# Cross-attention and FFN on one core: the opening of the first block in another order

## The edit

- Wq is loaded in four column quarters (one per group of heads) and no longer in four row quarters. Only quarter 0 is loaded ahead of the context and of Wk's first quarter; quarter 1 follows these, quarters 2 and 3 follow the mask.
- ScalarE rounds quarter 0, then the four x tiles, then the other quarters. VectorE subtracts only quarter 0 (before: all four); GpSimd subtracts quarters 1 to 3, after the mask bias.
- The reciprocal roots of the first block are made in two halves, each of two tiles, and tiles 0 and 1 are normalised once the first half is there.
- VectorE's statistics of the next block's four tiles move from ahead of the first maxima to slots 1 and 2, behind the maxima of slots 0 to 3. GpSimd's roots for them move to slot 3, and the normalising of tiles 0 and 1 from slots 1 and 3 to slots 4 and 5.
- In the first block the turns of x tiles 0 and 1 move from slots 2 and 5 to 5 and 6, K group 1 from slot 0 to slot 1, and the statistics of tile 0 of the block after the next from slot 5 to 8.
- 44 warm-up transpositions instead of 52.

```diff
--- before.py
+++ after.py
@@ -54,7 +54,7 @@
 PANELS = MC // 2
 FB = NB // 2
 HALF_K = KC // 2
-WARM_UP = 52
+WARM_UP = 44
 LAG = 3
 DEPTH = 8
 EPS = 1e-5
@@ -75,7 +75,7 @@
     8: [("q", 3, 1, 2)], 9: [("q", 3, 2, 4)], 12: [("q0", 0, 0, 1)], 13: [("q0", 0, 1, 4)],
 }
 X_SLOTS = {2: 0, 5: 1, 8: 2, 10: 3}
-X_FIRST = {2: 0, 5: 1, 8: 2, 9: 3}
+X_FIRST = {5: 0, 6: 1, 8: 2, 9: 3}
 X_LAST = {2: 0, 5: 1, 6: 2, 8: 3}
 
 
@@ -88,16 +88,19 @@
 PV_SLOTS = {3: 3, 7: 0, 11: 1, 15: 2}
 STATS_SLOTS = {5: 0, 9: 1, 13: 2, 14: 3}
 STATS_LAST = {5: 0, 7: 1, 9: 2, 11: 3}
+STATS_FIRST = {8: 0, 9: 1, 13: 2, 14: 3}
 RSTD_SLOT, RSTD_LAST = 15, 11
 APPLY_SLOTS = {1: 0, 3: 1, 6: 2, 7: 3}
 APPLY_LAST = {1: 0, 3: 1, 5: 2, 7: 3}
+APPLY_FIRST = {4: 0, 5: 1, 6: 2, 7: 3}
+COUNT_FIRST = {1: (0, 1), 2: (2, 3)}
 BIAS_SLOTS = {1: 0, 5: 1, 9: 2, 12: 3}
 BIAS_LAST = {1: 0, 5: 1, 9: 2, 10: 3}
 
 READS = {0: (0, 1), 1: (2,), 2: (3,), 3: ()}
 READS_FIRST = {0: (0, 1, 2, 3), 1: (), 2: (), 3: ()}
 
-KV_STEPS = {0: ("k", 1, 0, 4), 2: ("k", 2, 0, 4), 5: ("v", 0, 0, 2), 6: ("v", 0, 2, 4), 10: ("k", 3, 0, 4),
+KV_STEPS = {1: ("k", 1, 0, 4), 2: ("k", 2, 0, 4), 5: ("v", 0, 0, 2), 6: ("v", 0, 2, 4), 10: ("k", 3, 0, 4),
             11: ("v", 1, 0, 1), 14: ("v", 1, 1, 4)}
 WO_SLOTS = {6 + n: n for n in range(2 * KC)}
 PANEL_0_POOL = {6: ("s", 0), 7: ("s", 2), 9: ("lo", 0), 11: ("lo", 1), 13: ("lo", 2), 14: ("lo", 3)}
@@ -366,7 +369,7 @@
         stored = [sem(f"stored{t}") for t in range(2 * TILES)]
         in_mask = [sem(f"in_mask{b}") for b in range(B)]
         in_k, in_wk, in_v, in_bv, in_wo = sem("in_k"), sem("in_wk"), sem("in_v"), sem("in_bv"), sem("in_wo")
-        in_wq = [sem(f"in_wq{k}") for k in range(KC)]
+        in_wq = [sem(f"in_wq{c}") for c in range(KC)]
         in_rows, in_cols = sem("in_rows"), sem("in_cols")
         in_a = [sem(f"in_a{r}") for r in range(2)]
         in_w2 = sem("in_w2")
@@ -393,7 +396,7 @@
 
         k_ready = sem("k_ready")
         v_ready = sem("v_ready")
-        wq_ready = sem("wq_ready")
+        wq_first, wq_ready = sem("wq_first"), sem("wq_ready")
         maxed = sem("maxed")
         inverted = sem("inverted")
         q_out, o_out = sem("q_out"), sem("o_out")
@@ -419,6 +422,7 @@
         scaled = sem("scaled")
         eps_added = sem("eps_added")
         rstd_ready = sem("rstd_ready")
+        eps_first, rstd_first = sem("eps_first"), sem("rstd_first")
         biased = sem("biased")
         wo_step = sem("wo_step")
         turned_raw = sem("turned_raw")
@@ -461,11 +465,17 @@
 
             for t in range(TILES):
                 sp.dma_start(xn[:, t, :], x_v[0, 0, t]).then_inc(in_x[t], 16)
-            for k in range(KC):
-                sp.dma_start(wq_raw[:, k, :], wqT[k * P:(k + 1) * P, :]).then_inc(in_wq[k], 16)
+            def load_wq(c):
+                own = slice(c * P, (c + 1) * P)
+                sp.dma_start(wq_raw[:, :, own], rows(wqT)[:, :, own]).then_inc(in_wq[c], 16)
+
+            load_wq(0)
             sp.dma_start(ctx_raw[:], rows(ctxT)).then_inc(in_k, 16)
             sp.dma_start(wk_raw[:, :, :P], rows(wkT)[:, :, :P]).then_inc(in_k, 16)
+            load_wq(1)
             sp.dma_start(mask_sb[:, 0], mask_v[0, 0]).then_inc(in_mask[0], 16)
+            load_wq(2)
+            load_wq(3)
 
             for t in range(TILES):
                 sp.wait_ge(x_done, t + 1)
@@ -506,7 +516,7 @@
                     sp.dma_start(mask_sb[:, 1 - b], mask_v[1 - b, blk.i + b]).then_inc(in_mask[1 - b], 16)
                 if blk.before_last():
 
-                    sp.wait_ge(wq_ready, KC)
+                    sp.wait_ge(wq_ready, KC - 1)
                     sp.wait_ge(wo_step, 2 * KC)
                     sp.wait_ge(v_ready, B)
                     load_a(0)
@@ -738,8 +748,8 @@
 
                 tok = slice(0, P)
                 pe.wait_ge(x_hi_done, TILES)
+                pe.wait_ge(wq_first, 1)
                 for k in range(KC):
-                    pe.wait_ge(wq_ready, k + 1)
                     pe.matmul(dst[:, :], wq_hi[:, k, tok], xT_hi[0][:, k, :], start=(k == 0), stop=False)
                     pe.matmul(dst[:, :], wq_lo[:, k, tok], xT_hi[0][:, k, :], start=False, stop=False)
                 pe.wait_ge(x_out, TILES)
@@ -771,6 +781,8 @@
                         pe.wait_ge(x_out, blk.x_no(TILES - 1) + 1)
                     if blk.first and (kind, k0) == ("q0", 0):
                         pe.wait_ge(k_ready, GROUPS)
+                    if blk.first and kind == "q" and k0 == 0:
+                        pe.wait_ge(wq_ready, which)
                     if blk.first and (kind, which, k0) == ("q", 2, 0):
                         pe.wait_ge(k_ready, 3)
                     if blk.first and (kind, which, k0) == ("q", 3, 0):
@@ -801,7 +813,7 @@
                         turn(blk, u)
                     if u in blk.x_slots():
                         t = blk.x_slots()[u]
-                        if blk.first and u == min(X_SLOTS):
+                        if blk.first and u == min(X_FIRST):
                             pe.wait_ge(k_ready, 2)
                         x_turn(ring(blk, "x", t), t, blk.x_no(t) + 1)
                     if blk.pv(u):
@@ -929,11 +941,16 @@
                 wait(act, scored, units)
                 act.activation(qT[:, c % 2, :], src[:, :], ACT.Identity, bias=bq_col[:, c:c + 1]).then_inc(q_out, 1)
 
-            for k in range(KC):
-                act.wait_ge(in_wq[k], 16)
-                act.activation(wq_hi[:, k, :], wq_raw[:, k, :], ACT.Copy).then_inc(wq_hi_done, 1)
+            def wq_hi_out(c):
+                own = slice(c * P, (c + 1) * P)
+                act.wait_ge(in_wq[c], 16)
+                act.activation(wq_hi[:, :, own], wq_raw[:, :, own], ACT.Copy).then_inc(wq_hi_done, 1)
+
+            wq_hi_out(0)
             for t in range(TILES):
                 x_hi(t, X_BANK[t], t, 0)
+            for c in range(1, KC):
+                wq_hi_out(c)
             act.wait_ge(in_cols, 48)
             q_copy(0, JOB_BANK[0], 0, 0)
 
@@ -1149,7 +1166,7 @@
                 dve.bn_aggr(mean_var[:, t, :], stats[:, t, :]).then_inc(meaned, 1)
 
             def normalise(t, ready):
-                dve.wait_ge(rstd_ready, ready)
+                wait(dve, rstd_ready, ready)
                 dve.tensor_scalar(xn[:, t, :], xn[:, t, :], mean_var[:, t, 0:1], rstd[:, t:t + 1],
                                   ALU.subtract, ALU.mult).then_inc(normed, 1)
 
@@ -1218,23 +1235,16 @@
                 dve.tensor_scalar(kT[:, c], K_BANK[c][:, 0:B * KEYS].rearrange("p (b k) -> p b k", b=B),
                                   bk_col[:, c:c + 1], float(DK) ** -0.5, ALU.add, ALU.mult).then_inc(k_ready, 1)
 
-            def wq_lo_out(k):
-                dve.wait_ge(wq_hi_done, k + 1)
-                dve.tensor_tensor(wq_lo[:, k, :], wq_raw[:, k, :], wq_hi[:, k, :].bitcast(F32),
-                                  ALU.subtract).then_inc(wq_ready, 1)
-
-            wq_lo_out(0)
-            wq_lo_out(1)
             for t in range(TILES):
-                normalise(t, 1)
-            wq_lo_out(2)
-            wq_lo_out(3)
+                if t < TILES // 2:
+                    dve.wait_ge(rstd_first, 1)
+                normalise(t, int(t >= TILES // 2))
+            dve.wait_ge(wq_hi_done, 1)
+            dve.tensor_tensor(wq_lo[:, :, :P], wq_raw[:, :, :P], wq_hi[:, :, :P].bitcast(F32),
+                              ALU.subtract).then_inc(wq_first, 1)
             for t in range(TILES):
                 x_lo(t, X_BANK[t], t, 0)
             k_out(0)
-            for t in range(TILES):
-                count(t, 32)
-                mean(TILES + t, t)
 
             def v_out(b):
                 if b == 0:
@@ -1289,16 +1299,20 @@
                         late(*blk.unit(u - 1))
                     for ahead in (READS_FIRST if blk.first and c == 0 else READS)[j]:
                         read_scores(blk, 4 * c + ahead)
-                    stats_of = (STATS_LAST if blk.last else STATS_SLOTS).get(u)
+                    stats_of = (STATS_FIRST if blk.first else STATS_LAST if blk.last else STATS_SLOTS).get(u)
                     if stats_of is not None:
                         count(stats_of, blk.at(16, 48))
                     if blk.last and u == LAST_SLOTS - 1:
                         operand_lo_out(0, 0)
                     if not (blk.first and u == 0):
                         invert(*blk.unit(u - 1))
+                    if blk.first:
+                        for t in COUNT_FIRST.get(u, ()):
+                            count(t, 32)
+                            mean(TILES + t, t)
                     if stats_of is not None:
                         mean(blk.at(TILES, 2 * TILES + stats_of), stats_of)
-                    tile = (APPLY_LAST if blk.last else APPLY_SLOTS).get(u)
+                    tile = (APPLY_FIRST if blk.first else APPLY_LAST if blk.last else APPLY_SLOTS).get(u)
                     if tile is not None:
                         normalise(tile, blk.at(1, 2))
```

(19 more changed lines are left out.)

## What the kernel has to compute

```
x = x + attention(layernorm(x), ctx, mask; Wq, bq, Wk, bk, Wv, bv, Wo, bo)   # x: 2 x 2048 x 512, ctx: 2 x 128 x 512
    qh, kh, vh = heads(q @ Wq.T + bq), heads(ctx @ Wk.T + bk), heads(ctx @ Wv.T + bv)   # 16 heads of 32
    weights = softmax(where(mask == 0, -1e9, qh @ kh.T / sqrt(32)))
    out = (weights @ vh) @ Wo.T + bo
x = x + relu(layernorm(x) @ W1 + b1) @ W2 + b2                                # inner width 2048
layernorm: (x - mean) / sqrt(var + 1e-5), over the last axis
```

## The kernel as it stood

| what | value |
|---|---|
| time, median of 3 | 1029.85 us (1029.53 to 1030.59) |
| the profiled execution's own time | 1029.84 us |
| its span | 1028.1 us |
| TensorE busy | 1015.2 us, 99% of the span |
| VectorE busy | 733.5 us, 71% |
| ScalarE busy | 582.0 us, 57% |
| GpSimd busy | 648.3 us, 63% |
| TensorE's share of the chain that ended last | 94% |

### One profiled run, no edit

One profiled execution on the slowest core, in us unless ns is written; L12 is line 12 of the kernel. 1 busy time (PEld: TensorE's weight loads), 2 busy tenths in 40 slices (PEclk: granted clock), 3 DMA queues, 4 the chain that ended last, 5 costly groups with the idle time before them and its releaser, 6 DMA issues.

```text
span 1028.1 us, 19017 instructions
## 1 busy us (share of the span) xinstructions
PE 1015.2 (99%) x5796; PEld 814.5 (79%) x5796; DVE 733.5 (71%) x2074; ACT 582.0 (57%) x1617; POOL 648.3 (63%) x582
## 2 busy tenths in 40 slices
PE   8999999999999999999999999999999999999998
PEld 7677777777777688888888888888888888888887
DVE  7778888788788977466787566687746668546554
ACT  4788988888999743443644343454344364433431
POOL 2576566575787877566577657487756658665630
PEclk9999999999999999999999999999999999999999
DMA  9213222232333351212072221136121206121102
GB/s 302 99 32 89 83 89 93 73 101 80 118 90 98 113 185 41 83 42 82 21 246 68 68 91 42 42 122 209 41 83 42 78 26 210 58 73 50 41 21 82
DMA packets 78546, 92.69 MB, mean 90 GB/s; under 512 B 5360, under 2 KB 43760, under 8 KB 78448
## 3 DMA queue, kind: packets, MB, share of 16 engines
q1 hardware_dynamic: 78016, 91.51, 28.0%
q10 hardware_dynamic: 432, 0.01, 0.0%
HBM read 74.72 MB, written 16.78 MB: 89 GB/s over the span
## 4 chain that ended last, share of the span: by engine, by line
PE 94%; DVE 2%; POOL 1%; issue 1%; ACT 1%; DMA 0%; SPq 0%; DVEq 0%; ACTq 0%
PE bank L609 27%; PE bank L611 26%; PE bank L610 26%; PE bank L667 5%; PE bank L656 3%; PE bank L680 3%; PE bank L635 3%; PE bank L692 1%; POOL sc L1485 1%; PE bank L704 1%; DMA wq_raw<-in_wqT 0%; POOL res L1472 0%; ACT sc L922 0%; DVE sc L1280 0%; DVE oT_hi L1204 0%
## 5 line engine op out<-in xcount | busy, mean ns | idle before, releaser
L1335 DVE TENSOR_TENSOR res<-bank,res 128x512 f32<-128x512 f32 x256 | 175.5, 688 | 156.9 <-PE bank L611 153.8
L1485 POOL TENSOR_TENSOR sc<-sc,row_inv 128x512 f32<-128x512 f32 x128 | 138.8, 1088 | 108.5 <-DVE row_inv L1269 108.1
L1007 ACT ACTIVATE part<-bank,b_col 128x512 f32<-128x512 f32 x128 | 88.0, 688 | 205.5 <-PE bank L611 205.4
L922 ACT ACTIVATE sc<-sc,neg_max 128x128 f32<-128x128 f32 x512 | 198.2, 392 | 9.9 <-DVE neg_max L1280 9.9
L609 PE MATMUL bank<-w_hi,h_lo 128*128 128x512 f32 x512 | 199.6, 390 | 0.1
L611 PE MATMUL bank<-w_hi,h_hi 128*128 128x512 f32 x512 | 199.3, 389 | 0.0
L610 PE MATMUL bank<-w_lo,h_hi 128*128 128x512 f32 x512 | 199.2, 389 | 0.0
L609 PE MATMUL bank<-op_hi,a_lo 128*128 128x512 f32 x448 | 176.8, 395 | 0.1
L611 PE MATMUL bank<-op_hi,a_hi 128*128 128x512 f32 x448 | 174.6, 390 | 0.0
L610 PE MATMUL bank<-op_lo,a_hi 128*128 128x512 f32 x448 | 174.4, 389 | 0.0
L1021 ACT ACTIVATE h_hi<-part 128x512 fp32r<-128x512 f32 x128 | 81.0, 632 | 141.8 <-DVE part L1312 139.1
(11 more groups left out here) (85 smaller groups left out, 1841.3 us busy)
## 6 DMA issues: line engine op xcount, KB each, us to landing
a_raw<-in_w SPq DMA_DIRECT2D x64, 256.0 KB, 3.1
w_raw<-in_w SPq DMA_DIRECT2D x32, 512.0 KB, 3.5
xn<-in_x SPq DMA_DIRECT2D x32, 256.0 KB, 2.6
res<-in_x SPq DMA_DIRECT2D x32, 256.0 KB, 2.7
x_between<-res SPq DMA_DIRECT2D x32, 256.0 KB, 2.1
xn<-x_between SPq DMA_DIRECT2D x32, 256.0 KB, 3.4
res<-x_between SPq DMA_DIRECT2D x32, 256.0 KB, 4.2
out<-res SPq DMA_DIRECT2D x32, 256.0 KB, 2.4
```

The lines of the kernel that those rows point to most:

```text
L922: last = act.activation(sc[:, n, t, :], sc[:, n, t, :], ACT.Exp, bias=neg_max[:, n, t:t + 1], scale=-1.0, accum_out=row_sum[:, n, t:t + 1])
L1007: act.activation(part[k][:], UP_BANK[X][:, :], ACT.Relu if k == 3 else ACT.Identity, bias=b1_col[:, m:m + 1]).then_inc(lifted, 1)
L1335: dve.tensor_tensor(res_of(t), ACC_BANK[t % 4][:, :], res_of(t), ALU.add).then_inc(added, 1)
L1485: pool.tensor_tensor(sc[:, n], sc[:, n], row_inv[:, n, :].unsqueeze(2).to_broadcast([P, 4, KEYS]), ALU.mult).then_inc(scaled, 1)
```

## On the chip

New time over old: 1.0019, so close to no change.

| | median | runs from ... to | ratio to before |
|---|---|---|---|
| before | 1029.92 us (22 runs) | 1029.32 to 1030.91 | |
| changed | 1031.87 us (22 runs) | 1030.31 to 1034.09 | 1.0019, 95% interval 1.0013 to 1.0024 |

The changed kernel is 1.95 us slower in the median, 0.6 us above the top of the forecast range. Two things stand in this table: the shortest runs differ by 1.0 us, and the changed kernel's runs spread over 3.8 us where those of before spread over 1.6. The profiled execution of the changed kernel took 1032.20 us, with a span of 1030.4 us.

A forecast was written before the change was run, and what follows sets the result against it. Bound first by a chain of transfers, statistics and normalising, then by TensorE (99% busy). The 1.2 us lead becomes idle time: +0.2 us, up to +0.7, about +0.3 expected; predicted no change, 1030.1 us, range 1028.7 to 1031.3.

The forecast's parts named there:

- the lead of 1.2 us: First block: TensorE's first scores come about 1.2 us earlier; this becomes TensorE idle time before the second query projection.
- The start gets shorter: First block: normalising in halves brings first scores from 17.66 to 16.45 us, first maximum about 1.5 us earlier, at 17.65.
- The lead is given back to VectorE's order: Statistics behind the maxima: K group 2's copy ends at about 26.0 us, second query projection starts about 0.2 us later.
- The wait for V stays: First block: TensorE's wait of 1.3 us for V hangs on the same VectorE order and stays.
- The moved statistic of slot 8: Slot 5 to 8: puts 0.67 us ahead of a copy the last x transposition waits for; part may be absorbed.
- the sum of +0.3 us: Whole kernel: +0.2 us, up to +0.7 from the copy behind the moved statistic, about +0.3 expected.

## Review

### Why the prediction was wrong

The forecast was no change, 1030.1 us within 1028.7 to 1031.3. Measured were 1031.87 us: 0.6 us above the range and 0.19% more than before, with an interval (0.13 to 0.24%) clear of zero.

**The main cause.** The four statistics of the next block were moved from a place where VectorE has nothing else to do to one where TensorE waits for VectorE. In the changed kernel VectorE does nothing for 4.2 us ahead of the first maximum, then has 16 maxima, four statistics and two K copies in a row, and TensorE stops for 2.10 us, until 26.10 us, ahead of the query projection of head group 2. With the four statistics alone put back ahead of the maxima the changed kernel took 1029.49 us and not 1031.87. The same with 52 warm-ups in both took 1029.94 us and not 1031.96; there the statistics were done 0.30 us before the scores, so that they delayed no maximum, and TensorE's wait fell to 0.62 us. The stop costs twice: it uses up what the earlier start had gained, and in about half of the runs TensorE's clock falls behind it.

**The step that failed: idle time of TensorE was counted at its length.** The forecast let the lead of 1.2 us turn into idle time and put nothing on top of it. The gap became 2.10 us long. Besides the lead it holds the turn of x tile 0, some 0.4 us, which the change put behind the projection and the forecast did not mention. In a part of the runs the clock falls behind this gap. A trace of such a run (the changed kernel with 52 warm-ups and two statistics in later slots) shows the clock granted at 2.4 GHz up to and through the wait of 2.10 us, then at 1.2 GHz from 27.0 to 30.5 us, and 1.55 us lost against the same stretch at full clock. The Trainium skill, "TensorE: Matmul & The Clock Gate", Part 1, says that the array's clock goes to half when the engine has been too little busy, and this trace agrees. The mean granted clock of each run says which runs have such a fall: ten of the changed kernel's 22 have 0.998, and their median is 1033.1 us, while the median of the other twelve is 1030.80. With eight idle transpositions in the wait, which shorten it to 1.23 us and move no other work, no run of eleven had a clock below 0.999 or took more than 1030.94 us, and the median was 1030.80. (The same edit puts TensorE's later code back where it is with 52 warm-ups; that is not what helped, for with 52 warm-ups and the whole wait six of twelve runs had the fall.) So the 1.95 us of the result are 0.9 us that the runs at full clock lose, and 1.1 us that the median takes from the runs with the fall.

**The start gets shorter: right.** Forecast were first scores at 16.45 us and a first maximum at 17.65; the trace has 16.39 and 17.87. The maximum came 0.2 us later than forecast because the statistics had not held it back in the kernel before either: from the scores to the first maximum it was 1.51 us there and is 1.48 us now.

**The lead is given back to VectorE's order: right.** Forecast was that the copy of K group 2 ends at 26.0 us and that the projection behind it starts 0.2 us later than before; the copy ended at 25.99 and the projection started 0.25 us later (26.10 against 25.85).

**The wait for V stays: right in kind.** It is 1.02 us where it was 1.3, and ends 0.36 us later than before.

**The moved statistic of slot 8: the term was too small.** It was put at up to 0.7 us, with a part absorbed, and the sum of +0.3 us takes in only 0.1 of it. The trace has a wait of 0.83 us for the x tile behind it, and the turn of the fourth x tile starts 1.2 us later than before (45.40 against 44.19). Of this 0.3 us come back before 60 us, so the lag that stays is 0.9 us (0.36 + 0.83 - 0.3). With this statistic and the next in slots 10 and 11, and not 8 and 9, the wait vanished and 0.6 us came back. With the measured terms the forecast would have been 1030.8 us, inside its range, and that is what the runs without the fall take. This term alone would therefore not have made the forecast miss.

**What stays open.** The profiled execution of the changed kernel did not have the fall (its clock is full throughout the block) and lost 1.54 us at the turn of the feed-forward loop, at 684 us. There two packets of the queue that brings instructions start 0.3 us apart and take 1.7 and 2.5 us; in the trace of before they start 3 us apart and take 1.0 us. The Trainium skill, "Runtime: NRT & Kernel Launch", Instruction fetch mechanics, says that a taken branch whose target isn't at hand makes the engine wait for its fetch. The stop stands at a loop's turn and may be of that kind, but it is not shown: both packets have landed by 683.65 us, 2.0 us before TensorE goes on. One of eight traces has this stop. Whether the place of TensorE's code matters, which the eight missing warm-ups shift, is not settled. Against it is that with 44 warm-ups and the statistics ahead the runs lie much as with 52. For it is that of the changed kernel's runs at full clock three of twelve take 1031.58 us or more, and with the later code back at its old place none of six (52 warm-ups) and none of eleven (the wait filled) does. The kernel before with 44 warm-ups took 1031.11 us with a wide spread; a fall of the clock is in only two of its eleven runs, and the rest of that spread has no cause shown.

### What to carry to other kernels

Before moving small work "out of the way" of a critical step, look at whether its engine was idle there: the statistics stood ahead of the first maxima only on paper, since the scores came no earlier anyway. Behind the maxima they stood ahead of a copy that TensorE waits for. And where a change leaves TensorE an idle gap of some 2 us, count a possible fall of its clock on top of the gap; runs that fall in two groups, one with a slightly lower mean clock, are the sign of it, and one profile may show only one of the groups.

### What the runs showed that was not expected

- A wait of 2.10 us was enough for the granted clock to fall, in about half of the runs of the same program (10 of 22, 6 of 12, 8 of 11, by their mean clock of 0.998); with a gap of 1.23 or 0.62 us at the same place, none of the runs had the fall (0 of 11 each). It is not bound to this gap alone: one of 35 runs of the kernel before, and two of eleven of it with 44 warm-ups, have the same low mean clock.
- Behind the gap, the 1.2 GHz lasted 3.4 us and cost 1.55 us in the one trace that has it.
- Near the loop's turn, instruction packets of one engine took 0.9 to 1.8 us each when they started 2.3 us or more apart, and 1.7 and 2.5 us when two of them started 0.3 us apart.
